# Linear attention: key-value sums multiplied into the output weights, and queries divided by denominators made on four column quadrants

**Profiler page.** How to read it: one execution, slowest core, us unless ns; L and a number is a source line. 1 busy time by engine, 2 the same in 40 slices (tenths; PEclk the granted TensorE clock), 3 DMA queues, 4 the chain that set the end, 5 groups by cost and what they waited for, 6 DMA issues and landing times. The chain is left out here.

```text
span 4458.5 us, 90684 instructions
## 1 busy us (share of the span) xinstructions
PE 3762.3 (84%) x30091; PEld 2192.0 (49%) x30396; DVE 2786.1 (62%) x5240; ACT 2077.9 (47%) x3009; POOL 825.7 (19%) x497
## 2 busy tenths in 40 slices
PE   7589999999999999999974579959969895499990
PEld 4234444434434444443431368837834453389990
DVE  6567777877777787777762644353245546357773
ACT  6256665656666566666640232222222322236662
POOL 0422222222222222222210000000000000333335
PEclk9599999999999999999996689979989996799995
DMA  6311111101101111110115010000000000426663
GB/s 220 116 42 37 29 32 30 38 25 38 36 25 35 32 35 28 38 35 25 31 44 153 12 60 20 19 19 1 0 22 0 0 0 1 145 104 227 227 213 118
DMA packets 188618, 257.73 MB, mean 58 GB/s; under 512 B 72169, under 2 KB 147785, under 8 KB 182409
## 3 DMA queue, kind: packets, MB, share of 16 engines
q1 hardware_dynamic: 170781, 173.84, 13.4%
q0 software_dynamic: 17376, 78.13, 5.0%
HBM read 196.40 MB, written 68.29 MB: 59 GB/s over the span
## 5 line engine op out<-in xcount | busy, mean ns | idle before, releaser
L790 DVE TENSOR_TENSOR att_kmax<-att_kmax,again 128x512 f32<-128x512 f32 x1980 | 1326.6, 684 | 278.6 <-PE again L470 261.9
L662 ACT ACTIVATE att_prob<-score 128x1024 f32<-128x1024 f32 x1024 | 1043.4, 1023 | 544.9 <-DVE score L818 333.6
L470 PE MATMUL again<-att_q,att_k 96*128 96x512 bf16 (+3 forms) x2508 | 856.3, 369 | 39.4 <-DVE att_kmax L786 17.4
L557 PE MATMUL oacc<-att_prob,att_v 128*32 128x256 f32 (+1 forms) x8704 | 679.2, 390 | 0.0
L470 PE MATMUL score<-att_q,att_k 128*128 128x512 bf16 (+3 forms) x2129 | 571.7, 354 | 101.1 <-DMA att_q<-att_glo 58.1
L470 PEld LDWEIGHTS again<-att_q,att_k 96*128 96x128 bf16 x2508 | 217.5, 98 | 662.6 <-DVE att_kmax L790 416.8
L557 PEld LDWEIGHTS oacc<-att_prob,att_v 128*32 128x32 f32 x8704 | 218.3, 110 | 360.3 <-issue 332.2
L1869 POOL DMA_INDIRECT slots<-moe_xtok,places x64 | 64.1, 1002 | 1565.6 <-ACT moe_xtok L2056 1546.4
L715 POOL PARTITION_ALL_REDUCE att_allmax<-att_kmax x66 | 214.1, 3244 | 721.0 <-DVE att_kmax L790 678.3
L470 PEld LDWEIGHTS score<-att_q,att_k 128*128 128x128 bf16 x2434 | 225.6, 102 | 213.2 <-issue 100.8
L772 DVE TENSOR_TENSOR again<-again,att_band 128x147 f32<-128x147 f32 (+2 forms) x726 | 206.4, 284 | 160.0 <-PE again L470 157.7
(11 more groups left out here) (265 smaller groups left out, 6590.9 us busy)
## 6 DMA issues: line engine op xcount, KB each, us to landing
att_qband<-q_parts SPq DMA_DIRECT2D x216, 64.0 KB, 2.2
att_q<-q_parts SPq DMA_DIRECT2D x216, 64.0 KB, 2.2
att_k<-k_late SPq DMA_DIRECT2D x216, 64.0 KB, 2.2
att_k<-k_early SPq DMA_DIRECT2D x216, 64.0 KB, 2.2
slots<-in_blank SPq DMA_DIRECT2D x1, 9984.0 KB, 33.1
moe_xg<-slots SPq DMA_DIRECT2D x39, 256.0 KB, 2.9
results<-moe_y SPq DMA_DIRECT2D x39, 256.0 KB, 2.2
ffn_wb<-router_rows SPq DMA_DIRECT2D x64, 128.0 KB, 3.4
```

The costliest lines, as they stand in the source:

```text
L470: mm = nc.tensor.matmul(out[:, c - a:d - a], k[early][u][0:rows, kt * P:(kt + 1) * P], q[u][0:rows, c:d], start=True, stop=True)
L557: mm = nc.tensor.matmul(oacc[g * VC:(g + 1) * VC, a - g * QG:b - g * QG], v[u % 2][:, early, kt * VC:(kt + 1) * VC], prob[f % NPROB][:, a: ...
L662: nc.scalar.activation(prob[f % NPROB][:], score[f % 2][:], ACT.Exp, scale=0.25).then_inc(exp_done, 1)
L790: nc.vector.tensor_tensor(here, here, again[c][:], ALU.max).then_inc(again_read, 1)
```

**Old kernel.**

| what | us |
|---|---|
| median of 3 runs (lowest to highest) | 4452.39 (4447.47 to 4465.85) |
| the profiled execution, its own time | 4460.93 |
| its span | 4458.5 |
| the changed stage's loop, first instruction to last | 3268.8 to about 3678.7 |
| TensorE busy over the span | 3762.3 (84%) |
| start to start of fp32r matmuls, 512 columns, projection at 3395 to 3401 | 0.23 |
| the same, queries at 3419 to 3424 | 0.43 |
| ScalarE, one 128x512 activation | 0.60 to 0.62 |
| VectorE, one 128x512 two-operand instruction | 0.68 to 0.69 |

**Computes.**

```python
q, k, v = jnp.split(x @ Wqkv, 3, axis=-1)      # 16 heads of 64
q = elu_feature_map(q)                         # where(t > 0, t + 1, exp(t))
k = elu_feature_map(k)
kv = jnp.einsum('bhnd,bhnf->bhdf', k, v)
k_sum = k.sum(axis=-2)
qkv_out = jnp.einsum('bhnd,bhdf->bhnf', q, kv)
q_k_sum = jnp.einsum('bhnd,bhd->bhn', q, k_sum)
out = qkv_out / (q_k_sum[..., None] + EPS)     # EPS = 1e-6
return out.transpose(0, 2, 1, 3).reshape(B, N, INNER) @ Wout + bout
```

**Modification.** The product of queries and key-value sums is gone from the chunks: once, ahead of them, the 16 key-value matrices (8 pairs for each of 2 batches) are transposed and multiplied by the output weights (`turn`, `fold_in`), and split into high and low parts. Per chunk, the query features are multiplied by the spread inverse denominators (`divide`) and projected with the folded weights. The denominators of four pairs go to four groups of 32 columns of TensorE, and lie in 128 partitions. The inverse denominators are spread by two matmuls, of low and high part, whose result VectorE reads in PSUM. The queries of chunk n+1 alternate, pair by pair, with the inverses of chunk n. The feature is made from `exp(-relu(-t))` on ScalarE, in two activations. The loops over chunks are written out. Removed lines from `query` on are left out of the diff; they stand above.

```diff
-                                op2 = nc.vector.tensor_copy(ks[rows, bass.ds(b * PAIRS + p, 1), 2 * p + h:2 * p + h + 1],
+                                op2 = nc.vector.tensor_copy(ks[rows, bass.ds(b * PAIRS + p, 1), 2 * (p // 4) + h:2 * (p // 4) + h + 1],
...
-        wq, wo = pair("wq", [P, EK2, INNER]), pair("wo", [P, PAIRS, E])
-        load_split(nc, "law", [(t["wq1"].rearrange("(k p) n -> p k n", p=P), *wq),
-                               (t["wout"].rearrange("(k p) n -> p k n", p=P), *wo)])
+        wq = pair("wq", [P, EK2, INNER])
+        load_split(nc, "law", [(t["wq1"].rearrange("(k p) n -> p k n", p=P), *wq)])
+        fold = pair("fold", [P, B * PAIRS, E])
+        wo = m.sb("wo", [P, PAIRS, E])
         bo = m.sb("bo", [P, EK2])
-        spread_in = m.sb("spread_in", [2 * DQ, PAIRS, P])
-        spread = m.sb("spread", [2 * DQ, PAIRS, P], F32R)
+        ident = m.sb("ident", [P, P])
+        spread_in = m.sb("spread_in", [P, PAIRS, P])
+        spread = m.sb("spread", [P, PAIRS, P], F32R)
         xs = pair("xs", [P, EK2, CH])
-        eq, em, iv, of = ([m.sb(f"{n}{i}", [P, CH]) for i in range(2)] for n in ("eq", "em", "iv", "of"))
-        qf = m.sb("qf", [P, PAIRS, CH])
-        dn, rd = m.sb("dn", [2 * PAIRS, CH]), m.sb("rd", [2 * PAIRS, CH])
-        rs = m.sb("rs", [2 * DQ, CH], F32R)
+        kvt = [m.sb(f"kvt{i}", [P, P]) for i in range(2)]
+        neg, eq, of = ([m.sb(f"{n}{i}", [P, CH]) for i in range(2)] for n in ("neg", "eq", "of"))
+        qf = [m.sb(f"qf{i}", [P, PAIRS, CH]) for i in range(2)]
+        dn, rd = m.sb("dn", [P, CH]), m.sb("rd", [P, CH])
+        rs = pair("rs", [P, CH])
         os_ = pair("os", [P, PAIRS, CH])
         qacc = [m.ps(f"qacc{i}", [P, CH]) for i in range(2)]
-        num = [m.ps(f"num{i}", [P, CH]) for i in range(2)]
-        den, inv = m.ps("den", [P, CH]), m.ps("inv", [P, CH])
+        inv = [m.ps(f"inv{i}", [P, CH]) for i in range(2)]
+        den = m.ps("den", [P, CH])
         out = m.ps("out", [P, EK2, CH])
-        ready, b_in, xh, xl, q_mm, eq_rdy, em_rdy, qf_rdy = (
-            m.sem(n) for n in ("ready", "b_in", "xh", "xl", "q_mm", "eq", "em", "qf"))
-        iv_rdy = m.sem("iv")
-        den_mm, dn_rdy, rd_rdy, rh_rdy, rl_rdy, num_mm, inv_mm, of_rdy, oh, ol, out_mm, x_rdy = (
-            m.sem(n) for n in ("den_mm", "dn", "rd", "rh", "rl", "num_mm", "inv_mm", "of", "oh", "ol", "out_mm", "x"))
...
+                def query(n, p):
+                    if p == 0:
+                        pe.wait_ge(xl, n + 1 + ONE)
+                    if n or p >= 2:
+                        pe.wait_ge(qf_rdy, n * PAIRS + p - 1 + ONE)
+                    for k in range(EK2):
+                        mm = product3(nc, qacc[p % 2][:], [w[:, k, p * P:(p + 1) * P] for w in wq],
+                                      [a[:, k, :] for a in xs], k == 0, k == 1)
+                    mm.then_inc(q_mm, 1)
+                def denominators(n):
+                    pe.wait_ge(dn_rdy, n + ONE)
                     for p in range(PAIRS):
+                        if p % 4 == 0:
+                            pe.wait_ge(qf_rdy, n * PAIRS + p + 4 + ONE)
+                        g = p % 4 * DQ
+                        mm = nc.tensor.matmul(den[g:g + DQ, :], ks[:, n // CPB * PAIRS + p, :], qf[n % 2][:, p, :],
+                                              start=(p < 4), stop=(p >= 4), skip_group_check=True)
+                    mm.then_inc(den_mm, 1)
+                def turn(i):
+                    if i >= 2:
+                        pe.wait_ge(kvt_rdy, i - 1 + ONE)
+                    nc.tensor.transpose(inv[i % 2][:, 0:P], kv[:, i, :], ident[:]).then_inc(turned, 1)
+                def fold_in(i):
+                    pe.wait_ge(kvt_rdy, i + 1 + ONE)
+                    if i >= 2:
+                        pe.wait_ge(fold_l, i - 1 + ONE)
+                    nc.tensor.matmul(out[:, i % 2, 0:E], kvt[i % 2][:], wo[:, i % PAIRS, :], start=True,
+                                     stop=True).then_inc(fold_mm, 1)
+                def inverse(n, p):
+                    g = n * PAIRS + p
+                    if p == 0:
+                        pe.wait_ge(rl_rdy, n + 1 + ONE)
+                    if g == 0:
+                        pe.wait_ge(kvt_rdy, NF + ONE)
+                    if g >= 2:
+                        pe.wait_ge(of_rdy, g - 1 + ONE)
+                    nc.tensor.matmul(inv[g % 2][:], spread[:, p, :], rs[1][:], start=True, stop=False)
+                    nc.tensor.matmul(inv[g % 2][:], spread[:, p, :], rs[0][:], start=False, stop=True).then_inc(inv_mm, 1)
                 def project(n):
+                    if n:
+                        pe.wait_ge(x_rdy, n + ONE)
+                    else:
+                        pe.wait_ge(fold_l, NF + ONE)
                     for p in range(PAIRS):
                         pe.wait_ge(ol, n * PAIRS + p + 1 + ONE)
                         for e in range(EK2):
+                            mm = product3(nc, out[:, e, :], [w[:, n // CPB * PAIRS + p, e * P:(e + 1) * P] for w in fold],
                                           [a[:, p, :] for a in os_], p == 0, p == PAIRS - 1)
                     mm.then_inc(out_mm, 1)
+                for p in range(PAIRS):
+                    query(0, p)
+                denominators(0)
+                pe.wait_ge(b_in, 64 + ONE)
+                turn(0)
+                for i in range(NF):
+                    if i + 1 < NF:
+                        turn(i + 1)
+                    fold_in(i)
+                pe.wait_ge(ready, 1 + ONE)
+                for n in range(NCH):
+                    for p in range(PAIRS):
+                        inverse(n, p)
+                        if n + 1 < NCH:
+                            query(n + 1, p)
+                    if n + 1 < NCH:
+                        denominators(n + 1)
+                    project(n)
             @block.scalar
             def _(act):
+                def x_high(n):
                     act.wait_ge(q_mm, n * PAIRS + ONE)
+                    nc.scalar.activation(xs[0][:], x[:, :, n * CH:(n + 1) * CH], ACT.Copy).then_inc(xh, 1)
+                def feature(n, p):
+                    g = n * PAIRS + p
+                    act.wait_ge(q_mm, g + 1 + ONE)
+                    if g >= 2:
+                        act.wait_ge(eq_rdy, g - 1 + ONE)
+                        act.wait_ge(qf_rdy, g - 1 + ONE)
+                    nc.scalar.activation(neg[p % 2][:], qacc[p % 2][:], ACT.Relu, scale=-1.0).then_inc(neg_rdy, 1)
+                    act.wait_ge(neg_rdy, g + 1 + ONE)
+                    nc.scalar.activation(eq[p % 2][:], neg[p % 2][:], ACT.Exp, scale=-1.0).then_inc(eq_rdy, 1)
+                def turned_out(i):
+                    act.wait_ge(turned, i + 1 + ONE)
+                    if i >= 2:
+                        act.wait_ge(fold_mm, i - 1 + ONE)
+                    nc.scalar.activation(kvt[i % 2][:], inv[i % 2][:, 0:P], ACT.Copy).then_inc(kvt_rdy, 1)
+                def fold_high(i):
+                    act.wait_ge(fold_mm, i + 1 + ONE)
+                    nc.scalar.activation(fold[0][:, i, :], out[:, i % 2, 0:E], ACT.Copy).then_inc(fold_h, 1)
+                def inverse_high(n):
+                    act.wait_ge(rd_rdy, n + 1 + ONE)
+                    act.wait_ge(inv_mm, n * PAIRS + ONE)
+                    nc.scalar.activation(rs[0][:], rd[:], ACT.Copy).then_inc(rh_rdy, 1)
+                def high(n, p):
+                    act.wait_ge(of_rdy, n * PAIRS + p + 1 + ONE)
+                    act.wait_ge(out_mm, n + ONE)
+                    nc.scalar.activation(os_[0][:, p, :], of[p % 2][:], ACT.Copy).then_inc(oh, 1)
+                x_high(0)
+                for p in range(PAIRS):
+                    feature(0, p)
+                x_high(1)
+                act.wait_ge(b_in, 64 + ONE)
+                nc.scalar.activation(spread[:], spread_in[:], ACT.Copy).then_inc(ready, 1)
+                turned_out(0)
+                for i in range(NF):
+                    if i + 1 < NF:
+                        turned_out(i + 1)
+                    fold_high(i)
+                inverse_high(0)
+                for n in range(NCH):
                     for p in range(PAIRS):
+                        high(n, p)
+                        if n + 1 < NCH:
+                            feature(n + 1, p)
+                    if n + 2 < NCH:
+                        x_high(n + 2)
+                    if n + 1 < NCH:
+                        inverse_high(n + 1)
             @block.vector
             def _(dve):
+                def x_low(n):
                     dve.wait_ge(xh, n + 1 + ONE)
+                    nc.vector.tensor_tensor(xs[1][:], x[:, :, n * CH:(n + 1) * CH], xs[0][:].bitcast(F32),
                                             ALU.subtract).then_inc(xl, 1)
+                def feature(n, p):
+                    g = n * PAIRS + p
+                    dve.wait_ge(eq_rdy, g + 1 + ONE)
+                    if n >= 2:
```

(99 more changed lines are left out.)

28 lines of the change are left out of this document (removed).

**Estimate beforehand.** It took a circle of ScalarE and VectorE to bound the pairs: 30 us for eight, about 46 a chunk for 50.4, 30 saved over seven; with setup, queries and folds some 25 saved, so 4427 us, 4400 to 4466 in 8 of 10.

**Effect.** Run time went down by 0.61%.

| | before | changed |
|---|---|---|
| median us (lowest to highest) | 4452.3 (4447.5 to 4465.9) | 4425.2 (4422.9 to 4435.8) |
| ratio, 95% interval | 1 | 0.9939 (0.9923 to 0.9956) |
| span of the profiled execution, us | 4458.5 | 4420.8 |
| the changed stage, us | 430.1 | 399.0 |

A forecast was written before the change was run, and what follows sets the result against it.

The forecast's parts named there:

- The circle of two engines: Chunk pairs: ScalarE and VectorE wait on each other from division to next division, 3.8 us a pair, 30 for eight.
- the little overlap: In a pair's chain of ScalarE and VectorE steps: only high part and relu overlap a little; no size given.
- A chunk of 46 us: Whole chunk, pairs through last denominators, projection and addition: about 46 us in place of 50.4.
- The last denominators of a chunk: Behind a chunk's eight pairs, ahead of the projection: 1.5 us.
- the projection: End of a chunk: 48 matmuls 0.23 us apart, 11.2 us, or 13 with a start at the low clock.
- 30 us over seven chunks: Seven chunk steps of about 46 us in place of 50.4: 30 us saved.
- The last chunk: Final chunk of the stage: stays near 24 us.
- The setup: Stage start, ahead of the first queries: saves 5 us.
- The first queries: Queries of the first chunk, ahead of the chunk steps: save about 8 us.
- The folds: Sixteen one-time chains of transpose, copy, matmul and two splits: add about 20 us.
- The way to be slower: TensorE stays at low clock through the projection, 20.6 us; chunk 54, kernel 4480 us; slower by over 0.5%: 0.12.
- both removals: TensorE work in the chunks: key-value product removed, 73.0 us, and denominators packed, 64.7 us before.

**Why the prediction was right, and what it left open.**

**The main cause** is twofold: the rearranged loop, in which queries and inverses run side by side, and the packing of the denominators on four groups of 32 columns. The kernel became 27 us faster (4452.3 to 4425.2 us; the changed stage 430.1 to 399.0 us in the traces). With the packing undone and the key-value product back on TensorE, so that only the rearranged loop and the one-time folds remain, the stage took 413.3 us and the kernel 0.9974 of before: 16.8 us of the stage's 31.1. That is a balance too: the stage from the first division on is 21.2 us shorter, setup and first queries are 7.9 shorter, and the folds put 12.3 us more ahead of the first division. The rearranged loop has several parts (queries beside inverses, `x` split earlier, relu in place of a minimum, inverses read in PSUM without a copy, loops written out), and how the gain divides among them is not shown. Taking the product out again gives 1.2 us (412.1), and packing the denominators 13.1 (399.0). So the product of queries and key-value sums, the larger part of the TensorE work that was removed, contributed next to nothing in this loop. The two causes are not independent: in the old order the packed denominators alone gave the same 0.9941 as the whole change gave (0.9939), and the same denominators not packed gave nothing (1.0005).

**The circle of two engines was right.** The prediction said that the new order ties ScalarE and VectorE in a ring: division, high part, relu, exp, feature, low part, next division, 3.8 us for a pair. The trace has 3.93, in steps of 0.72, 0.54, 0.61, 0.66, 0.61 and 0.79 us from start to start. The 3.8 does not follow from the prediction's own terms: three times 0.69, three times 0.63 and six hand-overs of 0.04 are 4.2 us, and the little overlap that it allowed was not sized. In the trace two steps are shorter than the instruction that they leave, high part to relu (0.54 of 0.63) and feature to low part (0.61 of 0.69); the last is longer, as the next division waits for the low part of the same buffer to be written. So the mechanism was right, and the closeness of the size in part luck. Exchanging high part and relu/exp in ScalarE's order, with no work changed, took the pair to 1.99 us and the kernel to 0.9684 of before: the ring, and no engine's work, was the limit.

**A chunk of 46 us was right:** 45.6 and 46.6 by turns, 46.1 on average. The last denominators of a chunk were forecast at 1.5 us and took 1.9, at the low clock, and the projection at 13 us and took 12.2 in one chunk and 13.2 in the next.

**30 us over seven chunks was right.** The first chunk, from the first division to the first addition, took 45.4 us in place of 49.9, and the six steps behind it 276.5 in place of 302.8: 30.8 us in all. The last chunk, forecast at 24 us, took 23.1.

**What lies ahead of the chunks was mis-sized, term by term, and the errors mostly made up for each other.** The setup was forecast 5 us shorter and was 7.4 (22.8 to 15.3): some 2 us are output weights that are no longer split, as the kernel before with the fold alone has the same 2.3, and in the rest `x` is split ahead of the load of the spread matrix and no longer behind it. The first queries were forecast 8 us shorter and were 3.7 (22.9 to 19.2 us, to the denominators' first reading), since two PSUM banks and the chain of query, relu, exp and feature hold a pair at 1.84 us. The folds were forecast at 20 us and cost 12.3 (7.2 to 19.5 us from that reading to the first division): they take some 17.5 us, but the reciprocal of 3.35 us, which stood alone before, now runs under them. Together 1.2 us more where 7 were forecast. The whole comes to 31 us in the one trace and 27 in the median; forecast were some 25, for terms that add up to 23.

**The way to be slower did not come about.** It needed the low clock for the whole projection. TensorE does fall to the low clock in the half-idle pairs (granted clock 0.50 for 6.6 us of those read), and the projection starts there, but its matmuls are back at 0.23 us after 4 of them in one chunk and 9 in the next, where all 48 would have had to be slow.

**What it left open** is what pays. It named both removals, 73.0 us of the product and most of 64.7 us of denominators, ahead of the ring, and then compared whole chunks, so that the total came out without saying which part it was due to. By the ring that it had itself described, the product's TensorE time would have lain in idle time; one line on that would have settled it, and the folds would have stood there as a cost: 12.3 us more ahead of the first division, against some 2 us of setup and the 0.2 us that leaving the product out saves in the changed kernel. By these numbers, as an estimate, the fold makes the changed kernel about 10 us slower than it would be without. With the high part and relu/exp exchanged, so that the ring is gone, the product's removal is worth 42.3 us (stage 331.9 us with the product, 289.6 without). So the product's time is worth having where TensorE sets the pace; here the ring covered it.

**What to carry to other kernels.**

When two in-order engines hand one item back and forth more than once, add up the whole ring for one item before counting any engine's work: here it was 3.93 us with 2.0 us of VectorE in it, and exchanging two neighbours of one engine's order was worth 109 us of the stage. When a change removes work from an engine, ask at once whether that engine waits at that place: the same product was worth 0.2 to 1.2 us beside the ring and 42.3 us without it. Two parts of a change need not add: the packing was worth 30.4 us of the stage in the old order and 13.1 in the new. Undo each part in both orders before giving it a share.

**What the runs showed of the hardware.**

- fp32 products of 512 columns on four groups of 32 columns: eight passes took 1.06 us, against 3.59 us for eight of the 128-column form (16 in 7.03): 3.4 times faster. Four start 0.007 us apart, and the next four 0.45 us behind the first. The Trainium skill's page "TensorEngine Tiling (Array Packing)", section "Theoretical Speedup", gives up to 4 times for a small dimension of at most 32; the trace agrees with it as a bound.
- The width of the weights alone does not change a product's pace: fp32 passes against 16 columns (before) and against 128 (the denominators not packed) both came 0.43 us apart where they ran one behind another.
- TensorE at the low clock (granted 0.50) takes 1.94 us for the packed eight passes, 1.8 times as long. It was there after 5.07 us without work, and also from 3404.4 to 3411.0 in the pairs, behind 8 us in which it worked 4.4 us at a granted clock of 1.00.
- The reciprocal of 128x512 took 3.353 us, that of 16x512 3.341: 112 more partitions made no difference.
